# The last two layers of a decoder: from whole-layer stages to one pipeline of token tiles

## The edit

The last two layers become one block. A loop counts steps u, four for each token tile; every step makes the context scores of 32 queries against all keys, as four groups of 1632 keys whose 32 rows of scores stand below each other on the 128 partitions. VectorE transposes the exponentials in blocks of 32x32, straight from SBUF to SBUF, for the step before, and Z is loaded anew in the order of rows that fits those blocks. The row maximum over the four groups goes through a transpose of one column, a reduction on VectorE and four matmuls of one column. The products with Z run four to seven steps behind, 13 key blocks in a step, in two halves. All other work of both layers (own attention, norms, both feed-forward parts) is done tile by tile at a fixed step of its tile; gains, square roots (as a power) and part of the quantisation go to GpSimd. The rounding of layer 6's weights moves into layer 4, and each tile is stored when it is finished. Other arithmetic stays as it was.

```diff
             dve.wait_ge(inv_ok, 1)
             for j in range(T):
                 nc.vector.tensor_scalar(v[:, j, :], v[:, j, :], inv[:, j:j + 1], None, ALU.mult).then_inc(v_ok, 1)
+            dve.wait_ge(t_loaded, 32)
+            nc.vector.tensor_reduce(t_mean[:], t_nat[:], AX.X, ALU.add, apply_absolute_value=True).then_inc(mean_in, 1)
+            dve.wait_ge(mean_ps, 1)
+            chain.step(nc.vector.tensor_scalar(net.tern_scale[:, 0], bank[:, 6, 0:2], 1.0 / (D * F), EPS, ALU.mult, ALU.max))
+            chain.step(nc.vector.reciprocal(net.tern_scale[:, 1], net.tern_scale[:, 0]))
+            for a in range(2):
+                round_clip(nc, chain, t_q[:, a], t_nat[:, a], net.tern_scale[:, 1, a:a + 1], t_work[:, a], -1.0, 1.0).then_inc(tq_ok, 1)
             for t in range(T):
...
@@ -1720,6 +1738,16 @@
                                  start=True, stop=True).then_inc(v_ps, 1)
             pe.wait_ge(v_ok, T)
             for t in range(T):
+                if t == 1:
+                    pe.wait_ge(mean_in, 1)
+                    nc.tensor.matmul(bank[:, 6, 0:2], net.ones[:], t_mean[:], start=True, stop=True).then_inc(mean_ps, 1)
+                if t == 5:
+                    pe.wait_ge(tq_ok, 2)
+                    out = bank[:, 7, :].bitcast(BF16)
+                    for c in range(2 * F // P):
+                        a, f = divmod(c, F // P)
+                        ins = nc.tensor.transpose(out[:, c * P:(c + 1) * P], t_q[:, a, f * P:(f + 1) * P], net.ident_b[:])
+                    ins.then_inc(tT_ps, 1)
...
-def full_width_attention(nc, net):
+def full_width_and_ternary(nc, net):
+    A, Q = 4, 32
+    KG = CB * Q
+    CW = KG // 4
+    NQ = A * T
+    WHOLE = (C - 3 * KG) // Q
+    REST = C - 3 * KG - WHOLE * Q
+    FIRST, LAST = -5, 4 * T + 18
     with ExitStack() as ctx:
...
+        def tile_of(u, first):
+            t, r = divmod(u - first, 4)
+            return t if r == 0 and 0 <= t < T else None
+        OWN, OWN_T, OWN_O, Y1 = -5, -4, -3, -2
+        CTX_O, Y2, FF_H, FF_O, Y3, XF, XQ, TH, AMAX, HQ, HQ_T, TO = 9, 10, 11, 12, 13, 14, 15, 16, 17, 18, 19, 22
+        def values_of(u):
+            t, part = divmod(u - 5, 4)
+            return (t, range(13 * part, min(13 * part + 13, CB))) if 0 <= t < T else (None, range(0))
 
...
+            sp.wait_ge(zp_zero, 1)
+            src = net.ins["ctx_1024"][0]
+            for a in range(3):
+                sp.dma_start(zp[Q * a:Q * a + Q, 0:CB, :],
+                             src[KG * a:KG * a + KG].rearrange("(b k) d -> k b d", k=Q)).then_inc(zp_in, 16)
+            sp.dma_start(zp[3 * Q:4 * Q, 0:WHOLE, :],
+                         src[3 * KG:3 * KG + WHOLE * Q].rearrange("(b k) d -> k b d", k=Q)).then_inc(zp_in, 16)
+            sp.dma_start(zp[3 * Q:3 * Q + REST, WHOLE, :], src[C - REST:C]).then_inc(zp_in, 16)
             sp.dma_start(w1[:], net.ins["L1_xattn_w1"]).then_inc(loaded, 16)
             sp.dma_start(w2[:], net.ins["L1_xattn_w2"].rearrange("(f p) d -> p f d", p=P)).then_inc(loaded, 16)
             for f in range(NF):
                 sp.dma_start(b1[:, f:f + 1], net.ins["L1_xattn_b1"][f * P:(f + 1) * P].rearrange("(p o) -> p o", o=1)).then_inc(loaded, 16)
             sp.dma_start(b2[:], net.ins["L1_xattn_b2"].partition_broadcast(P)).then_inc(loaded, 16)
-        LOADS = 16 * (9 + NF)
+            sp.dma_start(tb1[:], net.ins["L1_ffn_b1"].partition_broadcast(P)).then_inc(loaded, 16)
+            sp.dma_start(tb2[:], net.ins["L1_ffn_b2"].partition_broadcast(P)).then_inc(loaded, 16)
+            for t in range(T):
+                sp.wait_ge(done, t + 1)
+                sp.dma_start(net.out[0, t * P:(t + 1) * P], x[:, t, :]).then_inc(stored, 16)
+            sp.wait_ge(stored, 16 * T)
+        LOADS = 16 * (11 + NF)
...
+            def deviation(i, var, dst, power, ready):
+                pool.wait_ge(var_ok[i], ready)
+                chain.step(nc.gpsimd.tensor_scalar(dst, var, EPS, None, ALU.add))
+                nc.gpsimd.tensor_tensor(dst, dst, power, ALU.pow).then_inc(rstd_ok[i], 1)
+            def quantisation(k, t, width):
+                pool.wait_ge(s_ok[k], t + 1)
+                r, q, f = rinv[:, k, t:t + 1], step[:, k, 0, t:t + 1], factor[:, k, t:t + 1]
+                far = float(np.sqrt(width))
+                chain.step(nc.gpsimd.tensor_scalar(r, ssq[:, k, t:t + 1], float(width * 1e-6), None, ALU.add))
+                chain.step(nc.gpsimd.tensor_tensor(r, r, root[:, 0:1], ALU.pow))
+                chain.step(nc.gpsimd.tensor_scalar(r, r, far, None, ALU.mult))
+                chain.step(nc.gpsimd.tensor_tensor(q, amax[:, k, t:t + 1], r, ALU.mult))
+                chain.step(nc.gpsimd.tensor_scalar(q, q, EPS, 1.0 / QMAX, ALU.max, ALU.mult))
+                chain.step(nc.gpsimd.tensor_tensor(f, q, whole[:], ALU.pow))
+                chain.step(nc.gpsimd.tensor_tensor(deq[:, k, t:t + 1], q, net.tern_scale[:, 0, k:k + 1], ALU.mult))
+                return nc.gpsimd.tensor_tensor(f, f, r, ALU.mult)
+            deviation(4, net.mv[:, :, 1], net.rstd[:], root[:], 1)
+            pool.wait_ge(loaded, LOADS)
+            def gain(i, dst):
+                chain.step(nc.gpsimd.tensor_tensor(dst, dst, gains[:, i, 0, :], ALU.mult))
+                return nc.gpsimd.tensor_tensor(dst, dst, gains[:, i, 1, :], ALU.add)
...
+                t = tile_of(u, XF)
+                if t is not None:
+                    quantisation(0, t, D).then_inc(f0_ok, 1)
+                t = tile_of(u, AMAX)
+                if t is not None:
+                    quantisation(1, t, F).then_inc(f1_ok, 1)
+                t = tile_of(u, HQ)
+                if t is not None:
+                    pool.wait_ge(f1_ok, t + 1)
+                    chain.step(nc.gpsimd.tensor_scalar(hw[:], h[:], factor[:, 1, t:t + 1], QMAX, ALU.mult, ALU.min))
+                    chain.step(nc.gpsimd.tensor_scalar(hw[:], hw[:], -QMAX - 1, ROUND, ALU.max, ALU.add))
+                    if t >= 1:
+                        pool.wait_ge(hqT_ps, t)
+                    nc.gpsimd.tensor_scalar(hq[:], hw[:], -ROUND, None, ALU.add).then_inc(q1_ok, 1)
...
+                    nc.scalar.copy(y2_T[:], bank[:, 7, 0:P]).then_inc(y2T_sb, 1)
+                if 0 <= u < NQ:
+                    t, s = divmod(u, A)
+                    act.wait_ge(low_ok, u + 1)
+                    nc.scalar.activation(scores[:, u % 2, :], scores[:, u % 2, :], ACT.Exp, bias=low[:, u % 2:u % 2 + 1],
+                                         scale=scale, accum_out=total[:, t, s:s + 1]).then_inc(exp_ok, 1)
...
+                t = tile_of(u, TH)
+                if t is not None:
+                    act.wait_ge(pre_ok, t + 1)
+                    nc.scalar.activation(h[:], pre[:], ACT.Gelu).then_inc(gelu_ok, 1)
+                    act.wait_ge(gelu_ok, t + 1)
+                    nc.scalar.activation(sq[:], h[:], ACT.Square, accum_out=ssq[:, 1, t:t + 1]).then_inc(sq_ok, 1)
...
+            for u in range(FIRST, LAST + 5):
+                t = tile_of(u, XQ)
+                if t is not None:
+                    dve.wait_ge(f0_ok, t + 1)
+                    chain.step(nc.vector.tensor_scalar(xw[:], xf[:], factor[:, 0, t:t + 1], QMAX, ALU.mult, ALU.min))
+                    chain.step(nc.vector.tensor_scalar(xw[:], xw[:], -QMAX - 1, ROUND, ALU.max, ALU.add))
+                    if t >= 1:
+                        dve.wait_ge(xqT_ps, t)
+                    nc.vector.tensor_scalar(xq[:], xw[:], -ROUND, None, ALU.add).then_inc(q0_ok, 1)
+                t = tile_of(u, Y3)
...
+                t = tile_of(u, XF)
+                if t is not None:
+                    dve.wait_ge(x_ok, t + 1)
+                    statistics(3, x[:, t, :])
+                t = tile_of(u, AMAX)
+                if t is not None:
+                    dve.wait_ge(sq_ok, t + 1)
+                    nc.vector.tensor_reduce(amax[:, 1, t:t + 1], h[:], AX.X, ALU.max,
+                                            apply_absolute_value=True).then_inc(s_ok[1], 1)
+                def row_maxima(p):
+                    dve.wait_ge(s_ps, 2 * u + p + 1)
+                    if p == 0 and u >= 2:
+                        dve.wait_ge(tr_ok, u - 1)
+                    if p == 1:
+                        dve.wait_ge(tt_done, 2 * u + 1)
+                    at = slice(2 * CW * p, 2 * CW * (p + 1))
+                    nc.vector.tensor_tensor_reduce(out=scores[:, u % 2, at].rearrange("p (c k) -> p c k", k=CW),
+                                                   in0=bank[:, 2 * p:2 * p + 2, 0:CW],
+                                                   in1=pad[:, at].rearrange("p (c k) -> p c k", k=CW), scale=1.0,
+                                                   scalar=top[:, u % 2:u % 2 + 1] if p else -BIG, op0=ALU.add,
+                                                   op1=ALU.max, accum_out=top[:, u % 2:u % 2 + 1]).then_inc(tt_done, 1)
+                if 0 <= u < NQ:
+                    row_maxima(0)
```

(193 more changed lines are left out.)

636 lines of the change are left out of this document (247 added, 389 removed).

## The computation

```python
def layer5(y, Z):                                  # y = layernorm(x)
    sa = attention(y, y, y, causal=True)           # softmax(y y^T / sqrt(128)) y
    y = layernorm(y + sa, g1, beta1)
    ca = attention(y, Z, Z, causal=False)          # 1024 x 6404 scores, one head of 128
    y = layernorm(y + ca, g2, beta2)
    h = relu(y @ w1 + b1)                          # 128 -> 512
    return layernorm(y + h @ w2 + b2, g3, beta3)   # 512 -> 128
def layer6(xn):                                    # xn = layernorm(x)
    h = gelu(bitlinear(xn, w1, b1))                # 128 -> 512
    return bitlinear(h, w2, b2)                    # 512 -> 128
def bitlinear(x, w, b):                            # per token, whole weight matrix
    xn = x * rsqrt(mean(x * x) + 1e-6)
    s = 127 / max(abs(xn)); xq = clip(round(xn * s), -128, 127) / s
    ws = 1 / mean(abs(w));  wq = clip(round(w * ws), -1, 1) / ws
    return xq @ wq.T + b
x = x + layer5(layernorm(x), ctx)
x = x + layer6(layernorm(x))
```

## Where the time went without the edit

| | us |
|---|---|
| median of three executions (1175.87 to 1179.1) | 1177.82 |
| profiled execution (its span 1176.8) | 1178.6 |

### One profiled run, no edit

The page is one execution under the profiler, slowest core; times in us unless marked ns, Lnnn a source line. Parts: engine busy times, 40 slices in busy tenths (PEclk is TensorE's granted clock), DMA queues, the critical chain, the costliest instruction groups (busy, mean ns, idle before and its releaser), DMA issues. The chain is left out here.

```text
span 1176.8 us, 19822 instructions
## 1 busy us (share of the span) xinstructions
PE 918.1 (78%) x6162; PEld 504.1 (43%) x6222; DVE 663.1 (56%) x1729; ACT 547.5 (47%) x929; POOL 180.7 (15%) x105
## 2 busy tenths in 40 slices
PE   5568999836679889889889954686599999996622
PEld 2353443334442222233223222364357777776402
DVE  7777885246656567567567136444454444444387
ACT  3666566625566445455455643323334444442231
POOL 9869882040000000000000010000000000000000
PEclk8868999967689989999999996787799999998755
DMA  3766544035665445455454300001000000000000
GB/s 112 182 154 198 165 142 134 2 117 200 244 216 160 134 128 158 131 142 153 130 150 114 96 19 1 9 1 34 1 1 1 1 0 0 0 0 1 0 30 18
DMA packets 90866, 102.33 MB, mean 87 GB/s; under 512 B 35624, under 2 KB 60140, under 8 KB 90284
## 3 DMA queue, kind: packets, MB, share of 16 engines
q1 hardware_dynamic: 89992, 101.26, 30.2%
q10 hardware_dynamic: 804, 0.20, 0.1%
HBM read 90.27 MB, written 10.96 MB: 86 GB/s over the span
## 5 line engine op out<-in xcount | busy, mean ns | idle before, releaser
L1120 DVE CUSTOM_DVE_ANT_0 bank<-bank,x_bias,x_top 128x640 f32<-128x640 f32 x256 | 213.0, 890 | 88.4 <-PE bank L1261 88.1
L1081 ACT ACTIVATE x_work<-bank 128x512 f32<-128x512 f32 x320 | 183.2, 599 | 133.8 <-PE bank L1362 116.3
L723 POOL TENSOR_SCALAR r_zero<-r_raw 128x1024 bf16<-128x1024 int32 (+1 forms) x56 | 139.2, 2500 | 20.0 <-DMA r_raw<-in_mask_Bx1xSxS_ik 13.1
L1360 PE MATMUL bank<-x_q_aug,x_keys_x 96*128 96x512 bf16 x320 | 128.4, 401 | 12.2 <-DMA x_q_aug<-x_top_rows 8.1
L1362 PE MATMUL bank<-x_bias_T,ident_b 128*128 128x512 bf16 x292 | 116.9, 400 | 0.0
L1259 PE MATMUL bank<-x_keys_m,x_q_aug 96*128 x256 | 106.4, 417 | 8.4 <-DVE x_top L1120 3.5
L408 ACT ACTIVATE a_work<-bank 128x512 f32<-128x512 f32 (+3 forms) x192 | 85.3, 495 | 49.6 <-PE bank L650 40.6
L2052 PE MATMUL bank<-Z,d_pT 128*128 128x128 f32 x816 | 100.1, 277 | 0.0
L2028 PE MATMUL bank<-ZT,d_yq 128*128 128x512 f32 (+1 forms) x208 | 94.9, 592 | 2.4 <-DVE d_top L1915 1.3
L2052 PEld LDWEIGHTS bank<-Z,d_pT 128*128 128x128 f32 x816 | 96.1, 194 | 0.0
L1948 DVE CUSTOM_DVE_ANT_0 d_scores<-bank,d_zero 128x1024 f32<-128x1024 f32 (+1 forms) x49 | 54.4, 1111 | 66.5 <-PE bank L2028 66.5
(11 more groups left out here) (368 smaller groups left out, 1392.6 us busy)
## 6 DMA issues: line engine op xcount, KB each, us to landing
r_raw<-in_mask_Bx1xSxS_ik SPq DMA_DIRECT2D x48, 512.0 KB, 3.7
x_bias_T<-scr_bias SPq DMA_DIRECT2D x80, 256.0 KB, 2.6
x_bias<-scr_mask SPq DMA_DIRECT2D x56, 320.0 KB, 3.2
x_raw<-in_mask_Bx1xSxS_ik SPq DMA_DIRECT2D x3, 2560.0 KB, 10.9
x_keys_x<-scr_k SPq DMA_DIRECT2D x80, 48.0 KB, 1.9
scr_k<-x_k_kept SPq DMA_DIRECT2D x14, 240.0 KB, 2.3
x_keys_m<-scr_k SPq DMA_DIRECT2D x14, 240.0 KB, 2.7
Z<-in_ctx SPq DMA_DIRECT2D x5, 640.0 KB
```

What stands on the lines that cost most here:

```text
L723: nc.gpsimd.tensor_scalar(self.zero[:, slot, 0:b - a], self.raw[:, n % 3, 0:b - a], 0.0, None, ALU.is_equal).then_inc(self.marked, 1)
L1081: nc.scalar.activation(probs[:, n % 8, :], bank[:, 1 + n % 3, :], ACT.Exp).then_inc(exp_done, 1)
L1120: nc.vector.tensor_tensor_reduce(out=m_bank(n), in0=m_bank(n), in1=bias[:, qt, :], scale=1.0, scalar=top[:, at:at + 1], op0=ALU.add, op1=A ...
L1360: nc.tensor.matmul(out, keys_x[:AUG, kt, j, :], q_aug[:AUG, GH * g + j, b * 512:(b + 1) * 512], start=True, stop=False)
```

## Expected

TensorE was taken to bound the context loop, waits to bound the feed-forward parts. Block start 797 us, about 40 to the loop, 278 for 32 steps, 43 for the last tile, 2 for rounding: 1160 us, range 1105 to 1205.

## On the chip

The kernel now needs 4.3% more time.

| kernel | median, us | from | to | executions |
|---|---|---|---|---|
| before | 1176.84 | 1175.47 | 1179.1 | 4 |
| changed | 1229.86 | 1219.31 | 1234.95 | 4 |

The ratio of changed to before is 1.043, with a 95% interval of 1.0399 to 1.0462: the change makes the kernel 53 us slower. The profiled execution of the changed kernel took 1229.71 us, with a span of 1227.9 us. The layers ahead let the fifth layer start a few microseconds earlier or later from run to run (at 797.06 us before, 794.09 us in this trace).

What follows compares the result with a forecast made beforehand.

Steps and rivals of the forecast that it cites:

- TensorE's transposes go out, about 6 us a tile: In the context attention loop: the change removes TensorE's 51 transposes a tile, about 6 us a tile.
- Sixteen score matmuls take 3.1 us, 13 blocks of products 3.1 us: In each loop step: scores on four column groups run at once, 3.1 us for sixteen; 13 product blocks take 3.1 us.
- TensorE alone needs 7.7 us a step; 8.7 us a step with its waits, 278 us for 32: In the loop: TensorE's own work takes 7.7 us a step; waits for VectorE make it 8.7 us, 278 us for 32.
- The forecast of 9 to 11 us for steps with many small waits: In the loop: steps with the relu and the norms through GpSimd take 9 to 11 us, the first ones about 8.
- The last tile's products and its chain take about 43 us: Behind the loop: the last tile's products and its chain through twelve stages take about 43 us.
- The loop starts near 837 us, the weight rounding adds 2 us: Block start at 797 us plus about 40 us for reloading Z and first own attention; layer 4's weight rounding adds 2 us.
- The strongest way to the other side: GpSimd's chains and the hand-overs stretch the step to 9.8 us, 1195 us: In the loop: GpSimd's long small-operation chains and engine-to-engine waits stretch the step to 9.8 us, giving 1195 us.

## Afterwards

### Why the prediction was wrong

The prediction gave 1160 us, 1105 to 1205 us, and faster with a chance of 0.60. The kernel took 1229.86 us instead of 1176.84 us.

**The main cause.** The stages behind the second norm (two feed-forward products, a third norm, all of layer 6) were to hide in waits of the attention loop and in a short end. They do not. With all of them left out the changed kernel took 1112.87 us (one execution), so they cost 117 us of 1229.86. One after the other for all tiles, as before the change, they took 88 us (1088.8 to 1176.8 us of the trace), the rounding of layer 6's weights included, which the change moves to layer 4 for 1 us. In the changed kernel the 117 us lie in two places:

- The loop is 54 us longer with them. 17 us are the stages' own matmuls, on an engine that was busy 216.5 of 241.5 us without them and so had only 25 us to spare. 22 us are more idle time of TensorE: each stage stands in the programs of engines that work in order, and its waits hold up the next scores. Some 16 us are the attention's matmuls, which took longer at the lower clock granted (0.91 instead of 0.96).
- Behind the last scores another 66 us are left of them. Five of the eight tiles were unfinished there, and the chain of work that ended last ran over GpSimd for about 51 of the 90 us of the end.

**The two sides of the balance.** Counted from the first norm of layer 5 the block takes 54 us more than before. About 36 us of that is these stages: the block of 433.8 us less the 309.4 us to the last second norm of the kernel without them make 124.4 us, against 88.0 us. The other 18 us is the part up to the last second norm, 309.4 against 291.8 us. Two waits of about that size stand in those 309.4 us. TensorE starts the first tile's own attention 19 us late, because it waits for all constants, queued behind the new load of Z; and in the loop it waits 20.4 us in all for a small reduction on VectorE. The second of these was removed by an experiment. The first was not: all variants have it, and loading the constants ahead of Z is the obvious rival that no run tested.

**What moving the work gave.** With the three 512-wide quantising operations moved from GpSimd to VectorE alone the kernel took 1211.84 us. With GpSimd's chains of eight one-column operations cut to two as well it took 1200.34 us, but without a root, a bound and a reciprocal that the layer needs. With one maximum on VectorE, which waits for ScalarE's gelu, moved alone from ahead of the scores' maxima to the end of its step it took 1219.08 us; TensorE's idle time in the loop fell by only 2 us there, and a granted clock of 0.93 instead of 0.91 gave the rest of the loop's gain. The quantising operations on VectorE, this maximum at the end of its step and the small reduction ahead of the block transpose together gave 1189.93 us: 40 of the 53 us.

**Step by step:**

- "TensorE's transposes go out, about 6 us a tile." They went (54.3 us in all, 6.8 us a tile), but the gain came back as a wait. With the attentions alone in the loop TensorE waited 20.4 us for the reduction that stands behind VectorE's 1.87 us block transpose. With the reduction ahead of the transpose that kernel fell from 1112.87 to 1084.28 us, and TensorE was busy 168.50 of 170 us. The prediction had this wait in its list, with a transpose of 1.75 us; its own 1.2 ns an element gives 1.95 us for 1632 elements, and 1.87 us was measured. The new attentions alone were 18 us slower than the old ones, and 8 us faster with the better order.
- "Sixteen score matmuls take 3.1 us, 13 blocks of products 3.1 us." Right at full clock: the sixteen took 2.95 us. The four column groups do run at once, for by the 0.24 us that one block of 128 columns takes in the products, sixteen matmuls of 408 columns would take an estimated 12 us one after the other. The Trainium skill says so in "TensorEngine Tiling (Array Packing)", section Key Properties: tiles of the array work independently, weight loads and matmuls in parallel. The trace agrees with that. But the same sixteen took 5.67 us (at 851.94 us) where the granted clock was 0.50, that is 1.2 GHz instead of 2.4. In the first tile's steps TensorE was busy 32.35 of 43.6 us, behind a start of 28 us with 2.27 us busy, and the granted clock was 0.74; in the fifth tile's it was busy 37.89 of 45.7 us at 0.89. Without the stages it was 1.00 from the second tile on. The prediction took full clock everywhere.
- "TensorE alone needs 7.7 us a step; 8.7 us a step with its waits, 278 us for 32." This term failed, by 28 us: first scores to last block transpose took 306 us, 9.6 us a step. The first ten steps between block transposes took 8.1 us each, those from the eleventh to the thirtieth 10.5 us. The forecast of 9 to 11 us for steps with many small waits was near; the mean was too low, as nearly two thirds of the steps are of that kind. Over the 31 steps TensorE was busy 8.0 us and idle 1.5 us a step, instead of 7.7 and 1.0: the lower clock and the waits share the error.
- "The last tile's products and its chain take about 43 us." This term failed most. They took 90 us, 47 us more. The prediction counted one tile's way through twelve stages. In fact five tiles were unfinished: five of the eight last additions, four of the eight sets of quantising operations and seven of the sixteen chains of one-column operations came behind the last block transpose, in order on GpSimd. The prediction names no price for GpSimd's operations in this term. The three quantising operations took 2.10, 1.95 and 1.51 us a tile there, and 0.48, 0.43 and 0.43 us on VectorE when they were moved. Each chain of eight one-column operations took 3.0 us, of which the two powers 0.57 us each. Moving the former and cutting the latter took 26 of the 90 us away. The rest was not taken apart: many stages, one after the other, with a hand-over at each, at a granted clock of 0.65.
- "The loop starts near 837 us, the weight rounding adds 2 us." Near: the first scores were at 831.6 us, 37.5 us after the first norm instead of 40, and layer 4 took 53.7 us instead of 52.6. The delay of the constants by the load of Z was foreseen in this term, and is in the 19.09 us for which TensorE stood idle.
- "The strongest way to the other side: GpSimd's chains and the hand-overs stretch the step to 9.8 us, 1195 us." Both mechanisms were there, and the step came to 9.6 us, but this was priced in the loop alone, and the end was left at 43 us.

**What stays open.** With all three moves the kernel is still 13 us above before. Its end is 73 us long from the last block transpose on; how much of that a larger distance between tiles, fewer stages or larger tiles at the end would take was not tried. Nor was it tried to load the constants ahead of Z, or to let TensorE wait at the start only for what it needs: the 19 us of idle time there bound from above what the wait costs directly, and are more than the 13 us. The lower clock was read from traces, not separated by a run of its own.

### What to carry to other kernels

A stage moved into another stage's loop is free only if the engine that bounds the loop has time left for the stage's own work, and if the engines' programs can pass the stage without waiting: look at where in each in-order program its waits stand, and put the operation that frees the bounding engine first. Check in the trace whether a wait that was removed is gone or only stands in the next step. A software pipeline trades a serial stage over all tiles for its fill and drain: price the drain with every tile that is unfinished, at the measured speed of the engine that does it. Taking work from the bounding engine gives nothing while it then waits for whoever does the work instead. Idle time of TensorE was paid for twice here: as a wait, and by matmuls that took longer at a lower granted clock.

### What the runs showed of the hardware

- A 512-column fp32 operation with two arithmetic steps took 2.10 us on GpSimd where VectorE had taken 0.48 us, a factor of 4.4. The Trainium skill's "GPSIMD Engine Reference", section 3.1, measures a ratio of 1.96 for another operation, an add of two tensors of 2048 columns; for the operation of this kernel the measured 4.4 counts.
- The block transpose on VectorE of 1632 fp32 columns took 1.87 us, 1.15 ns a column, within 0.01 us in every step of the changed kernel.
- Some operations of VectorE took longer with GpSimd at work beside them, others did not. The same 128-column operation took 0.23 us with GpSimd idle and 0.60 us beside GpSimd's t_hw:

```profile
954.29 0.23 DVE L2046 TENSOR_SCALAR t_xw<-t_xw 128x128 f32<-128x128 f32 x1
...
1203.07 2.11 POOL L1941 TENSOR_SCALAR t_hw<-t_h,t_factor 128x512 f32<-128x512 f32 x1
1203.33 0.60 DVE L2046 TENSOR_SCALAR t_xw<-t_xw 128x128 f32<-128x128 f32 x1
1203.96 0.23 DVE L2049 TENSOR_SCALAR t_xq<-t_xw 128x128 bf16<-128x128 f32 x1
```

It was 0.60 us in each of the seven tiles where GpSimd worked beside it. The operation behind it (L2049) took 0.23 us beside t_hw as well as without it (at 954.55 us). A square with sum of 128 columns took 0.56 us beside GpSimd's work (at 993.05 us) and 0.29 us when GpSimd was idle (at 1199.41 us).
